# Folding a state-space transform over mirrored tokens: half the matmuls, a new storage order, and a new instruction order

## The chip, the cores and the metric

The kernel runs on one core of a Trainium2 chip. The metric is the device time of one execution in microseconds (us); lower is better. A program of this kind is written by hand down to the semaphores: five engines run their own instruction lists at the same time and wait for each other only where the code says so. They are TensorE (PE in the profile, with its weight loads as PEld), VectorE (DVE), ScalarE (ACT), GpSimd (POOL) and SyncE (SP), which here only issues DMA transfers.

## The reference, cut to what matters

The input is x of shape (4, 512, 128) and a context of 77 tokens. Four batches pass through four layers:

- a cross attention with 16 heads (softmax over 77 keys), added to x;
- a mixture of 8 experts, each 128 to 512 to 128 with relu, of which the two best per token are weighted and added (the kernel computes all 8 and weighs them);
- a text block: for each token the 32 largest of 77 scores in each of 4 heads, a softmax over them, then a FiLM modulation of the normed input (`xn * a + b`), a state-space convolution, a second modulation, a residual sum and a gelu network 128 to 512 to 128 with layer norms around it;
- an int8-style quantised matmul 128 to 128, added to its input.

The convolution is what the change rewrites. In the reference each 256-token half of a batch is convolved with a kernel K of 256 taps by way of a Fourier transform of length 512, and the second half also receives what the first half leaves over:

```
Kf = jnp.fft.rfft(K, n=n, axis=-1)
xf = jnp.fft.rfft(x, n=n, axis=1)
y = jnp.fft.irfft(xf * Kf.T[None], n=n, axis=1)[:, :L]
return y + x * D_skip
```

(The reference convolves over the whole sequence; the kernel splits it into two blocks of 256 tokens with the filter spectra of both.)

## The kernel before, in words

A batch is 4 tiles of 128 tokens (on 128 partitions) by 128 features. The work is cut into named steps such as `("moe_up", b, (h, e, c))`. Steps belong to streams: H the attention head, E the expert matmuls, C their accumulation, U and T the text block, O and Z what follows the text block, K the computation of the state-space filter, F and M set-up, W `warm` steps (matmuls whose result nobody reads, four records in the trace for each step of two matmuls). The text string `ORDER` (lines 235 to 249) merges the streams: `E3` means the next three steps of E. Every engine walks the same merged list and issues its own part of every step, so that string alone sets the order of each engine's instructions, and also of SyncE's transfers. `plan()` (396) expands it. A matmul result of most steps lands in one of four `side` banks of PSUM, taken in turn (`place_fills`, 439); experts have their own four banks.

Experts are the bulk: 16 units per batch (2 halves of tokens, 8 experts), each with 4 up matmuls of 256 columns (line 1015), 4 relu evictions on ScalarE (1286), 8 down matmuls of 128 columns (1027), and one accumulation on VectorE (`moe_add`, 1539).

The steps around the change, per batch b:

- `ln_stats`, `ln_aggr`, `ln_apply` for "text0" and "text1": layer norm of a half batch. Statistics on VectorE (1440, 1446), then GpSimd adds epsilon and raises to the power -1/2 (1917, 1921), then VectorE applies it, one instruction per tile (1457). Other norms ("ffn", "out", "quant" for b < 3) are applied by ScalarE instead (1237); for these GpSimd also computes minus mean times scale (1919, 1925). `on_act` (211) decides.
- `norm_T` (863), `text_q` (1043), `topk`: TensorE transposes and projects, then VectorE finds the 32 largest of 77 in four rounds per tile, each round four `max` (1553) and four `match_replace` (1568). `topw`, `topz`, `topn`, `topv` form the softmax weights; `am_T` and `film` (1071) turn them into the modulation.
- `film` ends on GpSimd (2002, 2004), a multiply and an add per tile, except for tiles 2 and 3 of the last batch, where VectorE does it (1595, 1597). The result is the tile `XM[:, i]`.
- `dft`: TensorE multiplies cosine and sine tables `FW` with `XM`. Contraction is over 128 tokens, so a block of 256 tokens takes two passes. For b < 3 both blocks of a batch share one call with 256 columns: 8 matmuls (line 1095, two records each in the trace). For the last batch each block has its own call with 128 columns: 8 matmuls (1085).
- `spectrum`: 14 VectorE instructions multiply with the filter spectrum (1655 to 1674; for the last batch 1606 to 1645). ScalarE first copies the result of `dft` to SBUF for b < 3 (1326).
- `idft`: the way back, 8 matmuls over table `FI` (1111), then VectorE multiplies with the second modulation out of PSUM (1684; 1680 for the last batch). `s4_out` (1691) and `s4_add` (1695) finish the residual.
- `ffn_up` (1120), gelu on ScalarE (1331), `ffn_down` (1132), norms, `quant_*`. In the last batch all of this runs by half batches.

The filter itself is made once at the start (`kgen_*`), with its own transform `kgen_dft` by the same loop as `dft` and corrections in `kgen_spec` (1878).

SyncE's first `smax_T` step (824 to 842) sends the row maxima of the attention scores to where the score matmuls read them, and then issues the expert weights W1 and W2 in 8 transfers of 512 KB, followed by the other tables and batches 1 to 3 of x.

Of the kernel before, what the change touches and what calls it, by code (L numbers as in the profile page):

```python
# [7 lines left out]
ALU = mybir.AluOpType  # L8
# [6 lines left out]
P = 128  # L15
# [41 lines left out]
C_COLS = [("ident", 128), ("sign", 1), ("cosrad", 1), ("sinrad", 1), ("cosoff", 1), ("sinoff", 1), ("p1sign", 1), ("cvec", CC), ("avec", CA),  # L57
# [153 lines left out]
def on_act(b, i):  # L211

    return (b < LAST and i in ("ffn", "out", "quant"))
# [22 lines left out]
H2 S M H S K H2 K H F K H F W M F3 K2 H K H5 K H K5 H W K2 W2 H5 W K H2 K H2 K4 W K2 H2 W H2 W H5 K2 W K2 H4 K3 H3 W4  # L236
H K2 W H E2 H E2 H E6 H2 E2 H3 K5 E4 H C H2 K E5 C H E4 K E3 H E2 C E3 K4 H3 E2 C K2 C E10 C E C E H2 E2 H E4 C U2 H
E3 H U E3 H U E4 C U E3 H3 E3 C H T E C H2 T3 H E H3 T E2 H E H4 E2 C T2 H4 T E2 H3 T3 E H E3 H E8 H2 C E C U E H2 T4
E H E C H3 E H2 E3 H T E C T E H E2 H E3 T E4 H U2 H2 C E2 U2 H2 E C U E3 H E2 T E C E2 T3 E7 H2 E C T H E2 H C U E4 H
E3 H T E3 C E5 H3 C E T2 H T2 E T E2 H2 T C T2 E H3 T6 E H2 E2 H4 E C H3 T E H E2 T U H E H O H U2 O E U E4 C U H E3 U  # L240
H3 T E H O E7 O2 C O2 C H E T E3 T E2 T2 E O E T C E2 H E T E H C H T H E H2 E2 T O E C H E2 C O T U2 E2 U H3 T E U H
E T2 E T U T2 E5 C T E2 H E3 H2 T2 O3 H T2 E H E C E2 T E2 T E4 C E2 T5 H O E3 T E T E C E2 C T2 O E H O U T E7 C E4
T3 H T C E3 O H E2 T E H T E O2 C E6 T E O2 H E2 O U2 O E H2 E2 H U O E O H3 U H2 C E O H C E3 C U H5 E2 T2 O2 T2 H3 O
H E2 O2 T H2 E2 H E3 C E3 C H E3 H3 O H E3 C E3 O E2 T4 E C H E O E C U4 T2 E2 O U E2 H2 U O E T E2 H3 O H T6 E5 H E3
H C E C O E2 U T3 E4 T2 E5 C E3 T E5 T C T2 O E C E3 O2 T2 E2 T E2 T E T C E2 C T E4 T O2 T3 E9 T2 O C O E O2 E O T U
E2 C E O U3 E4 C O E U E4 T2 O2 E5 C O C O E12 O T C T2 O C T4 E T E3 T O E2 U C2 U2 T U O U T U T7 O3 T3 O T5 U T3 Z3
T2 W T2 Z2 T Z T Z T O Z W O T Z T Z3 O5 Z2 O Z W2 Z2 O2 W Z2 O2 Z O2 Z2 W4 Z W O2 Z3 O W O W O Z W2 O Z O Z2 O Z2 O Z
O Z
# [190 lines left out]
def place_fills(order):  # L439
# [13 lines left out]
    for kind, b, i in order:  # L453
# [6 lines left out]
        for what, key in hold_fills(kind, b, i):  # L460
# [15 lines left out]
         + [("ks", 0), ("ks", 1), "kd", "kd0", "spec"])  # L476
# [14 lines left out]
def recurrent_layers(nc, x, w1, w2, wpack, vpack, cpack, rpack, gpack, r2pack, xpack, vctx, dftf, dfti, b2, tmask, vmask, out):  # L491
# [10 lines left out]
    with ExitStack() as ctx:  # L502
# [35 lines left out]
        FI = sb("FI", [P, 4, 2 * P])  # L538
# [191 lines left out]
        film_mul, xm_ready = sem("film_mul"), sem("xm_ready")  # L730
        y_a = sem("y_a")
        s4_a, s4_ready = sem("s4_a"), sem("s4_ready")
# [60 lines left out]
        def _(sp):  # L793
# [19 lines left out]
            for kind, b, i in order:  # L813
# [5 lines left out]
                if kind == "q_split":  # L819
                    for ready, piece, rows in (((q_hi, 0, (0, 3, 5)),), ((q_mid, 1, (1, 4)), (q_low, 2, (2,))))[i]:  # L820
                        sp.wait_ge(ready, b + 1)
                        for p in rows:
                            sp.dma_start(QA[PROWS * p:PROWS * (p + 1), :, :], Q3[:, piece, :]).then_inc(q_spread, 16)
                if kind == "smax_T":
# [7 lines left out]
                if kind == "smax_T" and b == 0:  # L832

                    for n in range(4):
                        sp.dma_start(W1[:, 2 * n:2 * n + 2, :], w1[2 * n:2 * n + 2].rearrange("e p h -> p e h")).then_inc(w1_in[n], 16)
                        sp.dma_start(W2[:, 2 * n:2 * n + 2, :, :].rearrange("p e c d -> p (e c) d"),
                                     w2[2 * n:2 * n + 2].rearrange("e (c p) d -> p (e c) d", p=P)).then_inc(w2_in[n], 16)
# [1304 lines left out]
```

## Time and profile before

| what | value |
|---|---|
| time, median of 3 | 492.82 us (492.7 to 493.01) |
| the profiled execution, its own time | 493.03 us |
| its span, first to last instruction | 491.2 us |
| mean granted clock of TensorE | 0.956 of full speed |
| TensorE busy | 445.7 us (91%), 3009 matmul records |
| VectorE busy | 367.9 us (75%) |
| ScalarE busy | 274.9 us (56%) |
| GpSimd busy | 145.8 us (30%) |
| chain that ended last | PE 81%, DVE 9%, ACT 5%, issue 3% |

The span has three parts. Until 78.55 us set-up, the first batch's attention and the filter alternate between engines. From there to 425.55 us expert matmuls run without pause. What remains of the last text block, the last state-space block and the quantised matmul follows, and there TensorE has gaps again. "Issue" in the chain is time in which an engine waited for nothing that the profile shows.

### The profile page before, as it was taken

What the parts mean: (1) busy time and instruction counts of PE and PEld (TensorE: products, weight loads), DVE (VectorE), ACT (ScalarE), POOL (GpSimd) and SP (SyncE); (2) the same over time, 40 slices, a digit from 0 to 9 for tenths busy, and PEclk for the clock granted to TensorE, in tenths of its full rate; (3) what the DMA queues carried; (4) which work ended last, traced back from release to release, by engine and by line L of the source; (5) the groups of instructions that cost most, each with busy time, mean ns of one, the idle gap of its engine ahead of it and who ended that gap; (6) DMA issues with size and microseconds to landing.
All of it is one profiled execution on the core that took longest, in us unless ns stands there. A gap on an engine that the chain in (4) does not pass through costs nothing.

```text
span 491.2 us, 9274 instructions
## 1 busy us (share of the span) xinstructions
PE 445.7 (91%) x3009; PEld 366.1 (75%) x3009; DVE 367.9 (75%) x1643; ACT 274.9 (56%) x592; POOL 145.8 (30%) x292
## 2 busy tenths in 40 slices
PE   4745989999999999999999999999999999957885
PEld 3323567989869888679978898779889889745674
DVE  5599858746577756849976995795576879889957
ACT  4545974864565465654676566636666543844040
POOL 5930221310211420142143543113263241363122
PEclk9855989999999999999999999999999999996999
DMA  7614910004000030000000200000000000000000
GB/s 205 85 32 144 349 53 2 1 13 53 3 3 1 1 65 2 5 1 1 1 1 25 43 1 4 21 2 1 1 1 1 1 23 2 0 3 0 22 1 21
DMA packets 16180, 14.70 MB, mean 30 GB/s; under 512 B 1211, under 2 KB 14275, under 8 KB 16132
## 3 DMA queue, kind: packets, MB, share of 16 engines
q1 hardware_dynamic: 16132, 14.11, 12.3%
q8 instruction: 24, 0.39, 0.3%
q14 instruction: 24, 0.20, 0.1%
HBM read 8.79 MB, written 1.05 MB: 20 GB/s over the span
## 4 chain that ended last, share of the span: by engine, by line
PE 81%; DVE 9%; ACT 5%; issue 3%; POOL 1%; DMA 1%; DVEq 0%; ACTq 0%; POOLq 0%
PE moe_y L1027 23%; PE moe_h L1015 23%; PE side L1132 3%; PE side L1095 3%; PE moe_h L1037 3%; PE side L1071 2%; PE side L1111 2%; PE side L1120 2%; PE side L863 2%; PE side L1154 2%; PE side L1051 2%; PE side L963 2%; PE side L965 2%; PE side L941 1%; PE side L925 1%
## 5 line engine op out<-in xcount | busy, mean ns | idle before, releaser
L1286 ACT ACTIVATE HT<-moe_h,W 128x256 f32<-128x256 f32 x256 | 114.9, 472 | 77.5 <-PE moe_h L1015 77.1
L1027 PEld LDWEIGHTS moe_y<-W,HT 128*128 128x128 f32 x1024 | 132.0, 192 | 9.8 <-issue 4.4
L1015 PE MATMUL moe_h<-xnT_moe,W 128*128 128x256 f32 x512 | 136.7, 382 | 1.6 <-ACT xnT_moe L1207 0.8
L1027 PE MATMUL moe_y<-W,HT 128*128 128x128 f32 x1024 | 134.7, 275 | 0.0
L1015 PEld LDWEIGHTS moe_h<-xnT_moe,W 128*128 128x128 f32 x512 | 87.5, 191 | 14.5 <-issue 5.8
L1539 DVE SCALAR_TENSOR_TENSOR X<-moe_y,RW,X 128x128 f32<-128x128 f32 x128 | 38.3, 341 | 16.7 <-PE moe_y L1027 15.8
L1568 DVE MATCH_REPLACE8 area<-TOP,area 128x77 f32<-128x77 f32 x192 | 40.6, 224 | 0.0
L1553 DVE MAX8 TOP<-area 128x8 f32<-128x77 f32 x192 | 31.2, 225 | 0.0
L1037 PE MATMUL moe_h<-W 128*128 128x256 f32 x112 | 30.0, 419 | 0.0
L1037 PEld LDWEIGHTS moe_h<-W 128*128 128x128 f32 x112 | 23.3, 214 | 6.6 <-issue 3.2
L1266 ACT ACTIVATE PT<-side 128x512 f32<-128x512 f32 x40 | 22.6, 595 | 7.7 <-PE side L941 4.0
L1475 DVE TENSOR_REDUCE mx<-side 128x6 f32<-128x462 f32 (+1 forms) x48 | 24.8, 578 | 2.7 <-PE side L925 2.4
L1984 POOL TENSOR_TENSOR TZ<-TZ,TM 128x4 f32<-128x4 f32 x14 | 2.8, 201 | 58.9 <-DVE TZ L1583 58.9
L1553 DVE MAX8 TOP<-side 128x8 f32<-128x77 f32 x64 | 10.8, 230 | 11.6 <-PE side L1052 11.5
L1071 PE MATMUL side<-FF,AMT 78*128 78x512 f32 x32 | 17.7, 636 | 1.1 <-ACT AMT L1310 1.1
L2002 POOL TENSOR_TENSOR area<-area 128x128 f32<-128x128 f32 x14 | 6.4, 455 | 40.6 <-ACT area L1319 40.6
L1300 ACT ACTIVATE area<-area 128x308 f32<-128x308 f32 x16 | 7.3, 457 | 18.8 <-DVE area L1561 18.8
L925 PE MATMUL side<-KM,QA 96*128 96x154 bf16 x128 | 13.6, 254 | 3.1 <-ACT FF L1196 3.1
L1132 PEld LDWEIGHTS side<-V,area 128*128 128x128 f32 x128 | 14.8, 192 | 1.4 <-issue 1.4
L1132 PE MATMUL side<-V,area 128*128 128x128 f32 x128 | 15.2, 276 | 0.7 <-ACT area L1331 0.7
L2062 POOL TENSOR_TENSOR area<-area,C 128x512 f32<-128x512 f32 x4 | 4.2, 1056 | 38.6 <-PE side L1154 32.5
L941 PE MATMUL side<-QA,KM 128*128 128x512 bf16 x32 | 11.3, 387 | 4.7 <-issue 4.6
(367 smaller groups left out, 838.2 us busy)
## 6 DMA issues: line engine op xcount, KB each, us to landing
W<-in_w SPq DMA_DIRECT2D x8, 512.0 KB, 7.9
QA<-Q SPq DMA_DIRECT2D x24, 128.0 KB, 3.9
X<-in_x SPq DMA_DIRECT2D x4, 256.0 KB, 7.3
KM<-area SPq DMA_DIRECT2D x6, 160.0 KB, 6.2
out_dram<-FO SPq DMA_DIRECT2D x3, 256.0 KB, 2.6
V<-in_vpack SPq DMA_DIRECT2D x1, 579.0 KB, 10.1
area<-in_gpack SPq DMA_DIRECT2D x1, 576.0 KB, 8.4
FW<-in_dftf SPq DMA_DIRECT2D x1, 512.0 KB, 7.8
```

The costliest lines, as they stand in the source:

```text
L925: mm = pe.matmul(dst[:, o:o + 2 * NK], QA[0:ZROWS, j, i * P:(i + 1) * P], KM[0:ZROWS, j, b, 0:2 * NK], start=True, stop=True)
L1015: pe.matmul(moe_h[n % 2][:, 0:HS], W1[:, e, c * P:(c + 1) * P], xnT_moe[:, b % 2, h * HS:(h + 1) * HS], start=True, stop=True).then_inc(mo ...
L1027: mm = pe.matmul(moe_y[m % 2][:, t * P:(t + 1) * P], HT[:, m % 2, c, t * P:(t + 1) * P], W2[:, e, c, :], start=(c == 0), stop=(c == HC - 1))
L1037: pe.matmul(moe_h[n % 2][:, 0:HS], W[:, 0:P], W[:, 0:HS], start=True, stop=True)
L1071: pe.matmul(dst[:], AMT[:, i % 2, :], FF[:, b, :], start=True, stop=True).then_inc(full, 1)
L1132: mm = pe.matmul(dst[:, t * P:(t + 1) * P], GL[:, c, o * P:(o + 1) * P], vc("w2f")[:, c * D:(c + 1) * D], start=(c == 0), stop=(c == HC - 1))
L1266: act.activation(PT[:, i % NPT, :], src[:], ACT.Exp).then_inc(read, 1)
L1286: act.activation(HT[:, m % 2, c, :], moe_h[n % 2][:, 0:HS], ACT.Relu, bias=wc("b1")[:, e * HC + c:e * HC + c + 1]).then_inc(moe_h_ready, 1)
L1475: dve.tensor_reduce(mx[:, i, :].rearrange("p (u j) -> p j u", u=2)[:, 3 * n:3 * n + pairs, :], src[:, 0:heads * NK].rearrange("p (j u k) - ...
L1539: ins = dve.scalar_tensor_tensor(X[:, b, t, :], moe_y[m % 2][:, k * P:(k + 1) * P], RW[:, b % 2, t, e:e + 1], X[:, b, t, :], ALU.mult, ALU ...
L1553: dve.max(TOP[:, a, h, r, :], s).then_inc(top_max, 1)
L1568: dve.match_replace(TW[:, h, :], TOP[:, a, h, r, :], s, PICKED)\
```

## The change

**Fold.** With frequencies taken at tokens shifted by half a step (m + 0.5), the cosine row of token 255-m equals that of token m for even frequencies and is its negative for odd ones; for sines it is the other way round. So the transform of 256 tokens needs only the sum and the difference of tokens m and 255-m, each with 128 tokens on the partitions. To bring the partners to the same partition, the host stores the second tile of each block in reverse (`tokens`), for x, the mask and the output. A new helper makes sum and difference on the engine that has just done `film`:

```
+        def fold(eng, b, r):
+            first, second, both = XM[:, HT_ * r, :], XM[:, HT_ * r + 1, :], XS[:, r, :]
+            eng.wait_ge(xm_ready, T * b + HT_ * (r + 1))
+            eng.tensor_tensor(both, first, second, ALU.add).then_inc(fold_ready, 1)
+            eng.wait_ge(fold_ready, 4 * b + 2 * r + 1)
+            eng.tensor_tensor(second, first, second, ALU.subtract).then_inc(fold_ready, 1)
```

Frequencies are sorted, even first and odd after, in all tables. `dft` is now 4 matmuls, each started and stopped alone:

```
+                if kind == "dft":
+                    outs = [free_for(pe, kind, b, i, n) for n in range(2)]
                     blocks = slice(0, NB) if b < LAST else slice(i, i + 1)
                     w = len(range(NB)[blocks]) * D
+                    pe.wait_ge(fold_ready, 4 * b + 2 * blocks.stop)
+                    for n in range(2):
+                        dst, full = outs[n]
+                        for q in range(2):
+                            src = XS[:, blocks, :] if n == q else XM[:, 1::2, :][:, blocks, :]
+                            mm = pe.matmul(dst[:, q * w:(q + 1) * w], FX[:, 2 * n + q, :], src, start=True, stop=True)
+                        mm.then_inc(full, 1)
```

`kgen_dft` keeps its 8 matmuls over `FW`; in `kgen_spec` two instructions with the sign column become four plain adds and subtracts of half the width.

**Way back.** For b < 3 `idft` is 4 matmuls that give an even part and an odd part. ScalarE copies the odd part to `YE`, VectorE adds and subtracts, then multiplies all four tiles in one instruction:

```
+                if kind == "idft" and b < LAST:
+                    dst, full = free_for(pe, kind, b, i)
+                    for y, c, o in ((YR, 0, 0), (YR, 1, 1), (YI, 0, 1), (YI, 1, 0)):
+                        pe.wait_ge(y_a, 12 * b + (10 if y is YR else 12))
+                        mm = pe.matmul(dst[:, o * 2 * D:(o + 1) * 2 * D], FX[:, 4 + (2 if y is YI else 0) + c, :], y[:, c, :, :],
+                                       start=(y is YR and c == 0), stop=(y is YI and c == 1))
+                    mm.then_inc(full, 1)
...
+                    act.activation(YE[:].rearrange("p k d -> p (k d)"), src[:, 2 * D:4 * D], ACT.Copy).then_inc(odd_ready, 1)
...
+                    dve.wait_ge(odd_ready, b + 1)
+                    dve.tensor_tensor(Y2[:, 0::2, :], even, YE[:], ALU.add).then_inc(s4_fold, 1)
+                    dve.tensor_tensor(Y2[:, 1::2, :], even, YE[:], ALU.subtract).then_inc(read, 1)
...
+                    dve.tensor_tensor(Y2[:], Y2[:], FCD[:, b % 2, :, 0:D], ALU.mult).then_inc(s4_fold, 1)
```

In the last batch `idft` keeps 8 matmuls of 128 columns per half (with tables that hold the signs), and one multiply.

**Text norms.** `on_act` now returns true for "text0" and "text1" in all four batches, so their `ln_apply` moves from VectorE to ScalarE, and GpSimd gains two instructions per half.

```
-    return (b < LAST and i in ("ffn", "out", "quant"))
+    return i in TEXT or (b < LAST and i in ("ffn", "out", "quant"))
```

**Transfers.** The 8 transfers of W1 and W2 are issued in the first batch's second `q_split` step instead of in `smax_T`, thus ahead of the row maxima. Table `FI` (512 KB) becomes `FX` (640 KB).

**Order.** `ORDER` is a new string over the same steps. Around the places that the prediction speaks of it reads, expanded:

```
first scores, before: smax_T  kgen_rnd kgen_rot kgen_sin kgen_exp kgen_ang  score.0  warm kgen_rnd kgen_rot warm warm  score.1 to 4
first scores, after:  kgen_rnd kgen_rot  smax_T warm kgen_sin kgen_exp kgen_ang  score.0 to 4  kgen_rnd kgen_rot warm
end of the experts, before: ... moe_down(last unit) moe_add x2, text1 norm, topk.1 round 2, ffn_up.2, norm_T text1, film.0, text_q.1,
                            topk.1 round 3, topw..topv, topk.2 rounds 0 and 1, ffn_down.2, ln_stats out
end of the experts, after:  ... topk.1 round 0, moe_down, ffn_up.2, topk.1 rounds 1 and 2, moe_down(last unit) moe_add x2, text1 norm,
                            film.0, topk.1 round 3, topw, ffn_down.2, norm_T text1, ln_stats out, topz..topv, text_q.1, topk.2 rounds 0 and 1
```

(`topk.1` is tile 1 of the last batch, and so on; `ffn_up.2` belongs to batch 2.)

## Rows read from the trace of the kernel before

**Rows 1.** Windows: stretch, length, busy us (count) of each engine, granted clock, DMA share, GB/s.
```profile
400.00:420.00 20.00, 20.00 (x126) 18.24 (x124) 18.79 (x85) 9.22 (x23) 3.04 (x8) 1.00 0.01 1
```

**Rows 2.** Waits of TensorE, 80 to 430 us: total us, times, longest.
```profile
PE moe_h L1015 <- ACT HT L1286: 0.7, 1, 0.7
```

**Rows 3.** The chain that ended last, up to the first expert matmul: start us, us, what.
```profile
39.43 4.58 issue
44.59 4.87 PE moe_h L1037 x12
...
55.08 2.14 PE side L1154 x64
...
78.55 1.10 PE moe_h L1015 x4
```

**Rows 4.** The same chain, expert stretch and its end.
```profile
217.50 3.45 PE side L1095 x16
...
406.81 3.45 PE side L1111 x16
...
423.76 1.79 PE moe_y L1027 x16
425.55 3.44 PE side L1120 x8
...
429.44 0.93 PE side L1071 x2
...
432.37 3.58 PE side L1132 x32
```

**Rows 5.** Timeline of VectorE after the experts: start, us, instruction, count [idle before].
```profile
432.41 0.68 DVE L1553 MAX8 TOP<-side 128x8 f32<-128x77 f32 x4 [0.90 <-PE side L1052]
...
435.98 0.69 DVE L1701 TENSOR_TENSOR area<-side,area 128x512 f32<-128x512 f32 x1
...
437.90 0.63 DVE L1553 MAX8 TOP<-area 128x8 f32<-128x77 f32 x4
...
458.31 0.29 DVE L1597 TENSOR_TENSOR area<-area,side 128x128 f32<-128x128 f32 x1
458.65 1.12 DVE L1737 SCALAR_TENSOR_TENSOR FO<-side,qa,rbc 128x128 f32<-128x128 f32 x4
460.04 0.42 DVE L1632 TENSOR_TENSOR area<-side,KR 128x256 f32<-128x256 f32 x1 [0.27 <-PE side L1085]
```

**Rows 6.** Timelines: two norms on VectorE, and GpSimd beside the first.
```profile
94.42 3.46 DVE L1457 TENSOR_SCALAR xn_head<-X,mv_attn,rstd_attn 128x128 f32<-128x128 f32 x4 [0.91 <-POOL rstd_attn L1921]
...
398.54 0.60 DVE L1457 TENSOR_SCALAR area<-X,mv_text,rstd_text 128x128 f32<-128x128 f32 x2 [2.21 <-POOL rstd_text L1921]
...
95.36 1.92 POOL L2063 TENSOR_TENSOR area<-area,C 128x1024 f32<-128x1024 f32 x1
```

**Rows 7.** Groups by line and shape: busy us, mean ns | idle before.
```profile
L1237 ACT ACTIVATE xn_out<-area,nmu_out,rstd_out 128x128 f32<-128x128 f32 x12 | 4.9, 481 | 1.5 <-POOL nmu_out L1925 1.5
L2002 POOL TENSOR_TENSOR area<-area 128x128 f32<-128x128 f32 x14 | 6.4, 455 | 40.6 <-ACT area L1319 40.6
```

**Rows 8.** The chain at the last batch's second transform.
```profile
458.61 1.41 PE side L1085 x12
```

**Rows 9.** Windows of two microseconds around the first scores, columns as in rows 1.
```profile
46.00:48.00 2.00, 2.00 (x6) 1.53 (x5) 2.00 (x5) 1.99 (x3) 0.00 (x0) 0.50 1.09 287
...
50.00:52.00 2.00, 1.00 (x13) 0.29 (x12) 2.00 (x4) 1.98 (x5) 0.00 (x0) 1.00 1.08 352
```

**Rows 10.** Timeline of VectorE: the maxima's low part, and the next filter step after rotation.
```profile
40.15 0.68 DVE L1481 TENSOR_TENSOR xT_head<-side,xT_head 16x512 bf16<-16x512 f32 x1 [0.15 <-ACT xT_head L1259]
...
44.65 0.69 DVE L1842 TENSOR_TENSOR area<-area,C 128x512 f32<-128x512 f32 x1
```

**Rows 11.** Timeline of SyncE: the last pieces of q.
```profile
25.86 1.89 SPq L823 DMA_DIRECT2D QA<-Q  x3
```

**Rows 12.** Timeline of ScalarE in the expert stretch: two relus.
```profile
412.49 0.91 ACT L1286 ACTIVATE HT<-moe_h,W 128x256 f32<-128x256 f32 x2 [0.85 <-PE moe_h L1015]
```

More of the change, by code:

```diff
@@ L1071, in _ @@
                     pe.matmul(dst[:], AMT[:, i % 2, :], FF[:, b, :], start=True, stop=True).then_inc(full, 1)
[L1072 to L1073 removed]
+                if kind == "kgen_dft":
                     outs = [free_for(pe, kind, b, i, n) for n in range(2)]
[L1075 to L1077 removed]
+                    pe.wait_ge(g_pool, GP["skip"])
+                    pe.wait_ge(dft_in, 32)
                     for k in range(2):
[L1080 to L1091 removed]
                         for n in range(2):
@@ L1096, in _ @@
                                                FW[:, k, (2 * n + q) * P:(2 * n + q + 1) * P],
-                                               src[:, k::2, :], start=(k + q == 0), stop=(k + q == 2))
+                                               KT[:, k::2, :], start=(k + q == 0), stop=(k + q == 2))
                             if k == 1:
                                 mm.then_inc(full, 1)
-                if kind == "idft":
-                    dst, full = free_for(pe, kind, b, i)
+                if kind == "dft":
+                    outs = [free_for(pe, kind, b, i, n) for n in range(2)]
@@ L1102, in _ @@
                     blocks = slice(0, NB) if b < LAST else slice(i, i + 1)
                     w = len(range(NB)[blocks]) * D
-                    for r in range(4):
-                        y = (YR if r < 2 else YI)[:, r % 2, blocks, :]
-                        if b < LAST:
-                            pe.wait_ge(y_a, 12 * b + (10 if r < 2 else 12))
-                        else:
-                            pe.wait_ge(y_a, 12 * b + (7, 15)[i] + (r >= 2))
-                        for half in range(2):
-                            mm = pe.matmul(dst[:, half * w:(half + 1) * w], FI[:, r, half * P:(half + 1) * P], y,
-                                           start=(r + half == 0), stop=(r + half == 4))
+                    pe.wait_ge(fold_ready, 4 * b + 2 * blocks.stop)
@@ new lines, in _ @@
+                if kind == "idft" and b == LAST:
+                    dst, full = free_for(pe, kind, b, i)
+                    for n, (y, c, near, far) in enumerate(((YR, 0, 4, 4), (YR, 1, 5, 8), (YI, 0, 6, 9), (YI, 1, 7, 7))):
+                        pe.wait_ge(y_a, 12 * b + (7, 15)[i] + (y is YI))
+                        for t, w in enumerate((near, far)):
+                            mm = pe.matmul(dst[:, t * D:(t + 1) * D], FX[:, w, :], y[:, c, i:i + 1, :],
+                                           start=(n + t == 0), stop=(n + t == 4))
```

118 lines of the change are left out of this document (59 added, 59 removed).

## The prediction

> **What bounds the kernel now.** The shares of busy time say only that TensorE is the fullest engine, 91% by the table above. The windows say where: in the expert stretch TensorE has no gap, and late in it VectorE is nearly full as well, 18.79 of 20 us [rows 1]. The waits of TensorE between 80 and 430 us are a single one of 0.7 us [rows 2]. So from the first expert matmul at 78.55 us [rows 3] to the end of the last at 423.76 + 1.79 = 425.55 us [rows 4] the time is the sum of TensorE's instructions, and what is taken out there shortens it, as long as the others keep up. Behind it VectorE takes over: its timeline from 432.41 to 460.04 us shows few gaps [rows 5]. Call 425.55 us E. The question is how much of a saving ahead of E survives to the end.
>
> **The transforms ahead of E.** A `dft` or `idft` for two blocks is 8 matmuls in 16 records, 3.45 us on the chain, all of it TensorE [rows 4] (three pieces of either line have this length). The new calls have 4 matmuls of the same 256 columns: 1.72 us each. The six calls of batches 0 to 2 give 6 x 1.725 = 10.35 us. `kgen_dft` stays. E moves by -10.35.
>
> **The ffn_up of batch 2** (3.44 us, starting right at E [rows 4]) now stands in the table ahead of the last expert unit: +3.44. E becomes 425.55 - 10.35 + 3.44 = 418.6 us. The 3.44 isn't lost, it leaves the tail.
>
> **From E to the tail.** Before, VectorE began the search in tile 2 at 432.41, 6.86 us after E [rows 5], because the transposition of text1 stood behind `ffn_up` on TensorE. After, it stands behind `film` (0.93) and `ffn_down` (3.58) [rows 4], at E + 4.5. From the end of `ffn_up` at 428.99 to the search took 3.4 us with 0.93 of `film` inside, so 2.5 to 3.4 remain; I take 3.1, since evictions of `film` stood in between too. The search starts at E + 7.6: +0.75. But what VectorE did from 435.98 to 437.90 behind `ffn_down` (add, statistics; 1.92 us) and 0.13 us of waiting for it fit into the pause ahead of E + 7.6, so all that follows comes 2.05 earlier. This needs one round of tile 1's search to be done ahead of E, as the table has it: the first two rounds of tile 2 with their subtraction take 435.98 - 432.41 = 3.57 us [rows 5], so a round is about 1.5.
>
> **Does VectorE keep up ahead of E?** From the first search of batch 3 to E the new table leaves TensorE about 14.3 us of matmuls and VectorE about 13.8 us (seven rounds, three accumulations, softmax sums), an estimate from rounds of 1.5 and the other rows. That is tight; if it is late, up to one round of 1.5 us spills past E. The text norm leaves VectorE, -0.6 [rows 6]; the new `idft` does its multiply by itself, +0.7 (nearest row the 0.69 of L1701 [rows 5]). These cancel.
>
> **Waits that are new.** (a) `dft` waits for the fold: two GpSimd instructions behind the last `film`, 2 x 0.455 = 0.9 us [rows 7], three times ahead of E. (b) `idft` of batches 0 to 2 makes ScalarE wait for TensorE in program order, and behind it stand the relus that free the expert banks. (c) The text norm on ScalarE waits for GpSimd's chain, and its two applications cost ScalarE 2 x 0.481 = 0.96 us [rows 7], eight times; the relus leave it 0.85 us idle a pair [rows 12]. All three are hidden where the table has expert matmuls between cause and effect, which it has for most (some 3.8 us between the last `film` and `dft` of batch 2). Bounds: nothing, or 3 x 0.9 for the folds and as much again for the rest, 5.4. Nearest is the one stop of 0.7 us, from a table just as dense [rows 2]: +0.7.
>
> **Fold against VectorE.** A norm of two tiles takes VectorE 0.60 us, one of four 3.46 us while GpSimd has a 1.92 us instruction beside it [rows 6]: VectorE stands until GpSimd is done. The fold adds 14 GpSimd instructions of 0.455 us, 6.4 in all [rows 7]. Twelve fall where VectorE has room, two in the tail where it has none: 0 to 0.9 us, 6.4 at worst, less than nothing where a removed norm would have been caught. I take +0.4.
> The Trainium skill (SBUF — State Buffer, "Who interferes with whom") says that not only VectorE's two-port modes but also its instructions with two SBUF inputs are shut out for the whole of a GpSimd instruction that reads SBUF. By it the spectrum and the residual sums are exposed as well, and the sum would take the 6.4 rather than the 0.4. For the norm the trace agrees: 3.46 us [rows 6].
>
> **The last batch.** The first half's `dft` hides behind VectorE. The second is on the path: after the last `film` add (458.31 + 0.29 = 458.60) VectorE spent 1.12 us on `FO` while TensorE did the last 12 of 16 records in 1.41, and waited 0.27 [rows 5, 8]. Now two folds of 0.29 and their waits, 0.62, come first, then 8 records, 0.94 us plus 0.14 to start, beside the same 1.12. From the add to the spectrum: 0.62 + 1.14 = 1.76 instead of 1.44: +0.3. Bounds: 0, if `FO` hid it, and 0.6. The final quantisation is in a new order: the first half's norm comes ahead of the second half's statistics (0.60 [rows 6]), and in return its shift is done while the second waits. 0 to 0.6; I take +0.2.
>
> **The head.** TensorE waited 4.58 us for the row maxima, then ran 12 records of warm steps, 4.87 us, between the first score and the second [rows 3], at half clock (0.50, 1.2 GHz); the full clock (1.00, 2.4 GHz) was there from 50 us on [rows 9]. In the new table the filter's rounding and rotation (what stands between 40.83 and 44.65 us [rows 10]) go ahead of the maxima on VectorE: +3.8. The warm steps between the scores are gone: -4.87. That is up to -1.0 for the exponentials, but ScalarE was full with the filter at the time, 1.99 of 2 us [rows 9]; I let 0.3 through. Against it: TensorE has done less when the scores start, so the full clock may come later. If it comes after the first filter matmuls (2.14 us at full clock [rows 3]), they take 2.1 longer, and the attention products ahead of them one more: +3.2. I take -0.3.
> The weights now precede the maxima on SyncE's queue. They go out from 25.86 + 1.89 = 27.75 us [rows 11]; 8 x 512 KB at 352 GB/s [rows 9] are 11.9 us, to 39.7, and the maxima were ready at 40.83 [rows 10] and will be later. No cost.
>
> **Sum.** In the order of the parts: -10.35 + 3.44 + 0.75 - 2.05 + 0.7 + 0.4 + 0.3 + 0.2 - 0.3 = -6.9. (At the first search of tile 2 it stands at -6.2, behind `ffn_down`'s add at -8.2, and waits, folds and head give 1.3 back.) The profiled execution took 493.03 us (span 491.2 and 1.8 around it), which gives 486.1; the median shown is 0.2 lower, so 485.9 us.
>
> **Rivals.**
> 1. *All of it arrives.* VectorE's pauses behind E shrink along (2.21 us was one of them for a text norm [rows 6], and that wait is now ScalarE's). 492.8 - 10.35 = 482.5. Against it: the searches stay as they are, and each waits for the one before.
> 2. *The full clock comes late in the head*: +3.2 instead of -0.3, 489.4. For it: the half clock lasted until the warm steps that go [rows 3, 9]. Against it: one step stands ahead of the first score and one behind the fifth.
> 3. *GpSimd shuts VectorE out* where it counts: half of the 6.4 us, and the late round of 1.5: 485.9 + 2.8 + 1.5 = 490.2. For it: rows 6 and 13.8 us of work in 14.3. Against it: most folds fall where VectorE pauses.
> 4. *Slower: ScalarE is held by the text norms.* It reaches the norm right after the aggregation and waits out GpSimd's chain, 2.21 us for VectorE in one case [rows 6], plus 0.96 of its own, less the 0.85 of slack [rows 12]: TensorE stops 2.3 us at eight places, 18 us: 504. It decides from 6.9 / 8 = 0.9 us a place. Against it: the norms of ffn, out and quant already go this way, nine of them, with one stop of 0.7 us in all [rows 2].
> 5. *The matmuls don't get half as long*, as each now starts and stops its own bank: 485.9 + 10.35 = 496.2. Nothing in 16 records of one length speaks for it.
>
> **Chances.** Forecast (484.3 to 487.5) 0.50, rival 1 0.17, rival 2 0.13, rival 3 0.12, rival 4 0.06, rival 5 0.02. The range takes the forecast's own and reaches into 1, 2 and 3: 482.3 to 490.3. 0.2%, 1 us, is about what a measurement can tell from no change; with rivals 4 and 5 above it the chances are faster 0.91, within 0.02, slower 0.07.
>
> **What would show it.** The L1095 and L1111 calls as 8 records in 1.72 us; hardly a wait of TensorE between first and last expert matmul; E near 418; the search of tile 2 at E + 7.6 with `ffn_down`'s add ahead of it; the last spectrum 1.8 us behind the last film add; first expert matmul near 78. It is wrong if TensorE's waits in the expert stretch exceed 2 us, if E is later than 420, if the head ends after 80, or if VectorE shows new gaps behind E.

## The result, and the profile after

The changed kernel took 488.59 us (median of 4 runs, 488.32 to 488.94) beside 492.91 us for the kernel before on the same chip: ratio 0.9909, 95% interval 0.9892 to 0.9927. It is 0.9% faster, 4.3 us. The forecast was 485.9 us, 6.9 less than before, so more than a third of the forecast gain did not come. The time lies within the stated range (482.3 to 490.3), but outside the forecast's own part of it (484.3 to 487.5), on the side of rivals 2 and 3. The profiled execution took 488.94 us, with a span of 487.2 us (491.2 before). Its busy time, from the page (engine, busy us, share, instructions):

```profile
PE 439.3 (90%) x2945; PEld 355.6 (73%) x2945; DVE 366.5 (75%) x1634; ACT 280.4 (58%) x611; POOL 156.5 (32%) x322
```

The expert stretch, as one window from the first expert matmul to E, the end of the last, and the window of [rows 1] (stretch, length, busy us and count of each engine, clock, DMA share, GB/s):

```profile
79.35:421.91 342.56, 340.57 (x2375) 287.85 (x2375) 252.96 (x1238) 215.31 (x486) 103.17 (x223) 1.00 0.06 10
...
400.00:420.00 20.00, 20.00 (x121) 16.70 (x120) 16.65 (x99) 13.27 (x29) 4.43 (x9) 1.00 0.00 1
```

TensorE is still full; VectorE has come down from 18.79 to 16.65 of 20 us and ScalarE gone up from 9.22 to 13.27. The waits of TensorE between 80 and 430 us, which answer [rows 2] (the two of 0.6 lie behind E):

```profile
PE side L1064 <- ACT qs L1280: 1.0, 1, 1.0
PE side L1056 <- ACT area L1228: 0.6, 1, 0.6
PE side L1064 <- ACT area L1301: 0.6, 1, 0.6
PE moe_y L1040 <- DVE X L1555: 0.5, 1, 0.5
```

The chain that ended last (start, us, what): an inverse transform, then ffn_up ahead of the last expert unit, its end, and what TensorE does to the first search of tile 2, as in [rows 4, 5]:

```profile
398.83 1.73 PE side L1114 x8
...
416.58 3.44 PE side L1131 x8
...
420.12 1.79 PE moe_y L1040 x16
421.91 0.86 PE side L1084 x2
422.77 3.57 PE side L1143 x32
...
429.29 0.04 DVE TOP L1569
...
453.07 0.30 DVE XS L789
453.38 0.02 issue
453.40 0.30 DVE area L791
453.70 0.14 issue
453.84 1.27 PE side L1108 x8
455.10 3.29 PE side L1122 x16
...
458.42 0.44 DVE area L1697
```

Read off these rows, with those of before, the 4.0 us between the two spans divide so:

| piece | before | after | difference | forecast |
|---|---|---|---|---|
| to the first expert matmul | 78.55 | 79.35 | +0.80 | -0.3 |
| expert stretch, to E | 347.00 | 342.56 | -4.44 | -6.2 |
| E to the first search of tile 2 | 6.86 | 7.38 | +0.52 | +0.75 |
| search to the end of the last film add | 26.19 | 23.76 | -2.43 | -2.05 |
| film add to the multiply behind the last idft | 4.20 | 5.37 | +1.17 | +0.3 |
| from there to the end | 28.4 | 28.8 | +0.4 | +0.2 |

The 0.4 us for the folds against VectorE had no single place in the forecast. Three pieces are off: the stretch by 1.8, the head by 1.1, the last transforms by 0.9.

### The profile page after: what moved, and what is told of

Same layout as the page of the kernel before. It is cut to its first block, busy times and chain, and to the rows that moved or that the text cites. A ratio compares the mean times of both kernels' runs of the same rounds, so it can differ in the third digit from the quotient of the medians.

```text
span 487.2 us, 9206 instructions
## 1 busy us (share of the span) xinstructions
PE 439.3 (90%) x2945; PEld 355.6 (73%) x2945; DVE 366.5 (75%) x1634; ACT 280.4 (58%) x611; POOL 156.5 (32%) x322
## 4 chain that ended last, share of the span: by engine, by line
PE 79%; DVE 10%; ACT 4%; issue 4%; POOL 2%; DMA 1%; DVEq 0%; POOLq 0%; ACTq 0%
PE moe_y L1040 24%; PE moe_h L1028 23%; PE side L1143 3%; PE side L1084 2%; PE side L876 2%; PE side L1131 2%; PE side L1165 2%; PE side L1064 2%; PE side L954 2%; PE side L976 2%; PE side L978 2%; PE side L938 1%; DVE area L1584 1%; PE side L1108 1%; PE moe_h L1050 1%
## 5 line engine op out<-in xcount | busy, mean ns | idle before, releaser
L1040 PEld LDWEIGHTS moe_y<-W,HT 128*128 128x128 f32 x1024 | 132.0, 192 | 9.6 <-issue 4.4
L1040 PE MATMUL moe_y<-W,HT 128*128 128x128 f32 x1024 | 134.5, 276 | 0.5 <-DVE X L1555 0.5
L1050 PE MATMUL moe_h<-W 128*128 128x256 f32 x112 | 28.7, 402 | 0.0
L1050 PEld LDWEIGHTS moe_h<-W 128*128 128x128 f32 x112 | 21.4, 201 | 4.7 <-issue 2.2
```

The source lines that it names most:

```text
L1040: mm = pe.matmul(moe_y[m % 2][:, t * P:(t + 1) * P], HT[:, m % 2, c, t * P:(t + 1) * P], W2[:, e, c, :], start=(c == 0), stop=(c == HC - 1))
L1050: pe.matmul(moe_h[n % 2][:, 0:HS], W[:, 0:P], W[:, 0:HS], start=True, stop=True)
```

## The experiments

The change has three parts that can be set one by one: the folded transforms, the new order of work, and the text norms on ScalarE. A fourth, the place of the expert weights' transfers, was not set by itself: it is the new one where the new transforms stand in the new order (also in the eighth experiment) and the old one in all others. The theory was that the transforms carry the gain, that the order moves work about, and that the norms are worth nothing. The rival was that the order carries it. The first three kernels put that to the test; the fourth is about the clock in the last batch.

The changed kernel was not run again beside the experiments. The kernel before took 492.91 us beside it and 493.58 to 494.13 us beside them, so an experiment and the changed kernel compare only to 1 or 2 us, whether by their times or by their ratios; smaller differences are read from the traces.

### The transforms alone

```diff
 def on_act(b, i):
-    return i in TEXT or (b < LAST and i in ("ffn", "out", "quant"))
+    return (b < LAST and i in ("ffn", "out", "quant"))
 ORDER = """
-H2 S M H S K H2 K H K F2 H M W2 F3 K3 H6 ...
+H2 S M H S K H2 K H K F H K F W M F3 K2 ...
...
```

(a diff to the changed kernel; the expert weights' transfers go back to smax_T too)

> The folded transforms alone: the changed kernel's folds, halved transforms and reversed second tile, but the order of work, the text norms (VectorE) and the place of the expert weights' transfers of the kernel before. Theory A (the transforms carry the whole gain, the new order only moves ffn_up of batch 2 ahead of the last expert and gives about as much back behind it): E, the end of the last expert matmul, moves from 425.55 by -10.35 plus new waits of 1 to 3 us, to 416 to 418; the first search of tile 2 follows at E + 6.9, and VectorE behind it is as before or with one more us; about 486 to 489, ratio 0.987 to 0.992. Rival B (the old order has nothing to hide the folds, so that the savings come back as waits of TensorE in the expert stretch): waits of TensorE between first and last expert matmul above 5 us, E at 420 or later, 491 to 494.

It took 498.83 us, ratio 1.0083 (1.0058 to 1.0109): slower than before, and neither theory's number. E is at 430.29. The stretch is 2.3 us longer than before with all of its transforms half as long. Waits of TensorE, 80 to 440 us, and the window of the stretch and two short ones in it:

```profile
PE side L1107 <- POOL area L792: 3.8, 2, 2.0
PE moe_y L1039 <- DVE X L1554: 3.0, 2, 2.0
PE side L990 <- DVE xn_head L1503: 1.0, 1, 1.0
```

```profile
80.99:430.29 349.30, 340.59 (x2366) 288.78 (x2367) 257.86 (x1244) 208.21 (x468) 98.56 (x208) 0.99 0.06 10
...
399.70:403.10 3.40, 3.40 (x11) 2.67 (x10) 2.85 (x8) 1.25 (x3) 2.82 (x8) 0.51 0.02 5
416.80:420.20 3.40, 3.40 (x14) 3.03 (x13) 2.43 (x20) 0.95 (x2) 1.54 (x4) 0.50 0.01 2
```

TensorE idles 349.30 - 340.59 = 8.7 us where it idled 0.86: the old order calls dft right behind film, so it stands and waits for GpSimd's fold, and it calls two accumulations too soon. And it pays twice: right after a stop of 2.01 us (at 399.2) and one of 1.98 (at 415.7) the granted clock was at 1.2 GHz for 3.4 us each, in which TensorE was full. At 2.4 GHz that work takes half, so the two cost another 3.4 us. The rival named this place and was too mild. The profile is that of the slowest of the six runs (495.48 to 499.43).

### The order alone

```diff
 ORDER = """
-H2 S M H S K H2 K H K F H K F W M F3 K2 ...
+H2 S M H S K H2 K H K F2 H M W2 F3 K3 H6 ...
...
```

(a diff to the kernel before)

> The kernel before with the new order of work and nothing else. Theory A: no matmul is gone; TensorE keeps its 10.35 us of the long transforms, ffn_up (3.44) stands ahead of E, so E near 429 to 430; the search of tile 2 at E + 7.4, ffn_down's add ahead of it (-2.05 behind), the head up to 1 us later: 492.8 + 3.44 + 0.5 - 2.4 + 0.9, so 493 to 496, ratio 1.000 to 1.006. Rival B (the order is the gain): 489 to 491.

504.88 us, ratio 1.0218 (1.0197 to 1.0239); E at 438.53, where 429 to 430 was expected. The stretch grew by 12.06 us, from 347.00 to 359.06. 3.44 of it is ffn_up; TensorE was busy for 351.52 us, 1.9 more than ffn_up explains (no run takes that apart), and idle for 7.5, 6.7 more than before. Most of the idle time has a name. The stretch, and waits of TensorE, 80 to 440 us:

```profile
79.47:438.53 359.06, 351.52 (x2423) 296.41 (x2423) 255.08 (x1247) 209.26 (x469) 94.71 (x197) 1.00 0.06 10
...
PE side L862 <- DVE area L1456: 5.5, 3, 3.0
```

L862 is the transposition of a text norm, L1456 VectorE's norm. The theory had no such wait, and fell here.

### The whole change without the ScalarE norms

```diff
 def on_act(b, i):
-    return i in TEXT or (b < LAST and i in ("ffn", "out", "quant"))
+    return (b < LAST and i in ("ffn", "out", "quant"))
```

> The changed kernel with the application of the text norms back on VectorE (before: ScalarE in the changed kernel). Theory A: it matters little, since both engines have room in the expert stretch; behind E VectorE has 0.6 us more per norm for one or two of them: 488.6 to 489.8, 0 to +1.2 against the changed kernel. Rival C (the norms on ScalarE take back part of the gain by holding the relus and evictions there): faster than the changed kernel by 0.5 to 2 us, with TensorE's idle time in the expert stretch down from 1.99 us.

497.26 us, ratio 1.0080 (1.0055 to 1.0104), some 8.5 us above the changed kernel. Neither theory A nor rival C had this. One line of the change, costed at nothing in the prediction, decides between 0.9% faster and 0.8% slower. The six runs spread from 495.12 to 499.43 us, and the profile is that of the fastest, so it shows the least of the loss. The stretch:

```profile
77.63:428.71 351.08, 341.58 (x2375) 287.12 (x2375) 256.69 (x1252) 210.68 (x472) 101.04 (x209) 1.00 0.06 10
```

9.5 us of idle time against 1.99. The timelines show one of its stops, first of VectorE and TensorE here (start, us, instruction, count [idle before <- what ended it]):

```profile
127.62 0.69 DVE L1902 COPY KI<-side 128x512 f32<-128x512 f32 x1 [0.17 <-PE side L1093]
128.23 0.48 DVE L1906 TENSOR_TENSOR KR<-KR 128x128 f32<-128x128 f32 x2
...
129.88 0.27 DVE L1912 MEMSET KI<- 1x256 f32 x1
130.08 0.40 DVE L1473 TENSOR_SCALAR area<-X,mv_text,rstd_text 128x128 f32<-128x128 f32 x2
...
130.63 0.41 PE L876 MATMUL side<-C,area 128*128 128x128 f32 x2 [3.04 <-DVE area L1473]
```

and then ScalarE at the same place in the changed kernel:

```profile
125.59 0.86 ACT L1248 ACTIVATE area<-X,nmu_text,rstd_text 128x128 f32<-128x128 f32 x2
129.54 0.38 ACT L1228 ACTIVATE area<-side 128x256 f32<-128x256 f32 x1 [3.08 <-PE side L876]
```

The new order has the evictions of kgen_dft ahead of the text norm on VectorE. They can't start before kgen_dft's matmuls end, so a norm of 0.4 us whose operands had long been there comes behind them and TensorE stops 3.04 us for its transposition. On ScalarE it is done before kgen_dft ends. Three more stops (0.99, 0.99 and 1.51 us, L876 <- DVE area L1473) are of the same line. The 0.6 us that the move takes off VectorE is the least of it; what counts is which queue the norm stands in.

### Two more warm steps at the end

```diff
-... O Z W3 T Z T Z T O Z T Z3 O5 ...
+... O Z W4 T Z T Z T O Z T W Z3 O5 ...
```

> The changed kernel with two more warm steps on TensorE in the last batch, one behind the third that is there and one behind the last film. In the changed kernel the granted clock fell to 1.2 GHz at 454.69 us and came back at 458.11, after TensorE had stood idle much of 446 to 454, so the last dft (8 records) took 1.27 us and the last idft 3.29 us for 16 records, against 1.95 for the latter in the kernel before. Theory D (1.17 us between the last film add and the multiply behind the last idft are the clock's): full clock there, idft back to about 1.95 us, 0.9 to 1.3 us faster than the changed kernel: 487.3 to 487.9. Rival: the new warm steps delay the dft by as much as they give (up to 1.2 us of their own in TensorE's queue), or the clock falls elsewhere: 488.3 to 489.8.

487.69 us (487.12 to 488.13), ratio 0.9870 (0.9851 to 0.9890): 0.9 us below the changed kernel by the times, 1.9 by the ratios. These alone would not show the effect, as the eleventh experiment, without the new steps, took 487.71 us. The traces do. First the window of the changed kernel around the last transforms, then of this one:

```profile
454.00:458.00 4.00, 4.00 (x23) 4.00 (x23) 3.39 (x11) 0.00 (x0) 1.27 (x1) 0.59 0.24 69
```

```profile
454.00:458.00 4.00, 3.55 (x32) 3.39 (x32) 3.93 (x13) 0.00 (x0) 1.27 (x1) 1.00 0.27 72
```

With the clock at full speed 32 records fit where 23 did, VectorE is full again, and film add to multiply takes 452.62 to 456.96 = 4.34 us, against 5.37 in the changed kernel and 4.20 before. So of the +1.17 us all but 0.14 was the clock. In the changed kernel the three warm steps stood together from 444.5 to 447.2, and TensorE was then idle for a good part of the time up to 454.

### The norms alone, and the two other pairs

The next three complete the table. Each is the one line of on_act on a kernel shown above: on the kernel before, on the order alone, on the transforms alone.

> The kernel before with one edit: the two instructions that apply each text norm are ScalarE's. Theory F (the move pays because the new order puts other VectorE work, such as the 2.5 us behind kgen_dft, ahead of a text norm whose transposition TensorE soon asks for; in the old order nothing of the kind stood there and TensorE waited 0.7 us in all): no stop to remove, so -1 to +1 against the kernel before. Rival G (ScalarE's norm is simply the better place, whatever the order): 3 us or more faster. Rival H (in the old order ScalarE is held in front of the relus by the norm, as the prediction's fourth rival says): 3 us or more slower, with relus late in TensorE's waits.

504.90 us, ratio 1.0218 (1.0183 to 1.0252). Theory F expected no change and fell; rival H, the mechanism of the prediction's fourth rival, is what happened. Its timeline of ScalarE behind the last expert (E at 430.66):

```profile
433.60 0.88 ACT L1237 ACTIVATE area<-X,nmu_text,rstd_text 128x128 f32<-128x128 f32 x2 [3.14 <-POOL nmu_text L1925]
434.49 1.28 ACT L1331 ACT_TABLE_LOAD   x1
435.79 2.42 ACT L1331 ACTIVATE area<-side,V 128x512 f32<-128x512 f32 x4
438.08 0.40 ACT L1217 ACTIVATE area<-side 128x256 f32<-128x256 f32 x1
```

In the old order the evictions of ffn_up, with the load of their table, stood behind the text norm. With the norm on VectorE they ran while GpSimd worked on the variance: before, the load was at 425.36 and L1217 at 429.61. Now ScalarE stands 3.14 us at the norm first and then does 3.7 us of this work before the eviction that the search waits for. The tail behind E is 71.9 us instead of 65.6. Inside the stretch TensorE waited 4.1 us in three stops for ScalarE's norms, and idled 5.6 us in all.

> The new order and the norms on ScalarE, with the long transforms (16 records, 3.45 us) of the kernel before. The order alone took 504.88 us, E at 438.54, with 5.5 + 1.5 + 1.4 us of TensorE's waits for a norm of VectorE. Theory F: these stops go as they went between the third experiment and the changed kernel (there 8.6 us): 504.9 - 8.6 = 496.3, and then what is left to the changed kernel's 488.6 is the transforms, 7.7 of the 10.35 that their matmuls take. Rival: only part of the stops goes, since the long transforms shift everything: 499 to 502.

496.65 us, ratio 1.0059 (1.0038 to 1.0079), as theory F had it (496.3). The stretch:

```profile
77.19:430.10 352.91, 350.35 (x2417) 296.60 (x2423) 249.94 (x1233) 214.25 (x483) 96.80 (x211) 1.00 0.06 10
```

This is the number to hold against the changed kernel, which differs from it by the transforms and by the place of the weights' transfers, for which no TensorE instruction in the stretch waits in either: 352.91 - 342.56 = 10.35 us, the 6 x 1.725 of the prediction. By the windows 9.78 of it is TensorE's busy time and 0.57 idle time. But this trace lacks the records of six matmuls in the stretch (x2417 beside x2423 weight loads), and 0.36 of the 0.57 is idle time just where two of them, of the scores, are missing. So at least 10.1 us of it is work; that the sum agrees to the hundredth is chance, as the times of one kernel spread by more.

> The folded transforms and the norms on ScalarE, in the order of the kernel before. The transforms alone took 498.83 us; TensorE waited 3.8 + 0.8 us for the fold in front of dft, and 3.0 us in front of moe_y for VectorE's accumulation. Theory I (the old order calls dft too soon behind film, so that the fold's latency stands bare; the norms have no part in it): 496.5 to 499, the waits for the fold unchanged at 3.8 and only the 3.0 smaller. Rival G (the norms alone carry it, the order is not needed): 487 to 490.

508.03 us, ratio 1.0286 (1.0252 to 1.0320), the slowest of all. The waits for the fold are unchanged at 3.8 us and the 3.0 in front of moe_y too; the norms added 4.1 us in the stretch, and in the tail (73.2 us) the same stop as above. Neither theory saw that.

The eight combinations, with times as medians and TensorE's idle time in the stretch:

| transforms | order | norms | ratio to before | stretch, us | idle, us | tail behind E, us |
|---|---|---|---|---|---|---|
| | | | 1 | 347.00 | 0.86 | 65.6 |
| x | | | 1.0083 | 349.30 | 8.7 | 67.3 |
| | x | | 1.0218 | 359.06 | 7.5 | 64.5 |
| | | x | 1.0218 | 351.66 | 5.6 | 71.9 |
| x | x | | 1.0080 | 351.08 | 9.5 | 64.6 |
| x | | x | 1.0286 | 353.23 | 13.5 | 73.2 |
| | x | x | 1.0059 | 352.91 | 2.6 | 64.0 |
| x | x | x | 0.9909 | 342.56 | 2.0 | 65.3 |

Any one part alone makes the kernel slower, any two do, and the three together make it faster. The two rows with both transforms and order have the transfers in their new place as well. The traces show no gain from that: with the clock's rise at the same time the first expert matmul stands at 79.47 us with the order alone and at 79.35 in the changed kernel, and at 77.19 with order and norms against 77.63 in the whole change without the norms.

### The old head

The changed kernel with the order of before up to the first expert matmul.

> The changed kernel with the order of the kernel before up to the first expert matmul (row maxima first, four warm steps between the first scores, the filter's rounding and rotation behind them, the second rotation behind the first experts), the new order from there. The first expert matmul was at 78.55 us before and between 76.85 and 79.44 in the four profiles of the new head. Theory J (the two heads are worth the same, and the spread between profiles is when the clock rises): first expert matmul at 77 to 79.5, time within 1 us of the changed kernel, 488 to 489.6. Rival K (the new head costs the 0.9 us seen): 487.4 to 487.8 and the first expert matmul near 78.5. Rival L (the old head costs more here, as the transforms' shorter matmuls warm less): first expert matmul beyond 80, 490 or more.

490.54 us (489.91 to 491.07), ratio 0.9933 (0.9907 to 0.9958). That is outside J's band for the time and short of L's mark for the head: its first expert matmul is at 79.44 us, 0.1 later than the changed kernel's, and the stretch 0.9 longer (343.44). (In the four profiles that the expectation speaks of, the first expert matmul is at 77.63 to 79.47 us.) The new head is worth 1.2 us by the ratios and 2.0 by the times, though the two intervals just overlap. The profile shows 0.9 us, all of it in the stretch, where the old head still has the filter's second rotation to do; that this is the cause is likely and not shown.

### Warm steps in the head

```diff
-H2 S M H S K H2 K H K F2 H M W2 F3 K3 H6 K3 H W K3 H5 ...
+H2 S M H S K H2 K H K F2 H M W2 F3 K3 H6 K3 H W K3 W3 H5 ...
```

(to the kernel with two more warm steps at the end; the tenth experiment adds four further ones ahead, three before setup_rhs and one before the first smax)

> The kernel of the fourth experiment (the changed kernel with two more warm steps in the last batch, 487.69 us) with three more warm steps of TensorE in the head, where it waits 6.4 us ahead of the first score (42.78 to 49.22 us in the fourth experiment's profile). At 1.2 GHz a step takes some 1.7 us, so the three fit. In that profile the clock came back to 2.4 GHz at 55.14 us, and some 6 us of TensorE's work on the chain from 49.2 on ran at 1.2 GHz. Theory M (the head waits for the clock here): full clock by about 50 us, 1.5 to 3 us less to the first expert matmul, 484.7 to 486.2. Rival N (the chain behind the scores is ScalarE's and GpSimd's, 63 to 77 us): the clock comes earlier and the first expert matmul moves by under 0.7 us, 487 to 487.7.

> As the ninth experiment, with four more warm steps ahead of it: three in TensorE's pause of 4.5 us from 25.2 us, one ahead of the first matmul for the row maxima. Theory M: the clock no longer falls at 28 us, or comes back earlier still, and the 1.0 us transposition of the maxima, the second score and more run at 2.4 GHz: 0.3 to 1 us less than the ninth. Rival N or a delay by the steps themselves (they stand in TensorE's queue ahead of the filter's setup and the maxima's matmuls): as the ninth, or up to 1.5 us more.

The ninth took 486.95 us (486.65 to 488.34), ratio 0.9855 (0.9835 to 0.9874); the tenth 485.61 us (485.23 to 486.67), ratio 0.9823 (0.9803 to 0.9842). In the ninth the clock rose at 45.8 instead of 55.1 us, as theory M had it, but the first expert matmul moved only from 78.84 to 78.26 (rival N for the head; the time lies between the bands of M and N). The windows show why; the changed kernel's first, then the tenth's, and then the first filter matmuls (L1165) in the changed kernel and in the ninth:

```profile
40.00:55.00 15.00, 7.71 (x24) 3.52 (x28) 15.00 (x23) 10.27 (x14) 0.00 (x0) 0.50 0.73 227
```

```profile
40.00:55.00 15.00, 11.34 (x50) 6.41 (x50) 15.00 (x23) 10.72 (x15) 0.00 (x0) 0.83 0.73 228
```

```profile
57.44 2.20 PE L1165 MATMUL side<-area 128*32 128x16 f32 x64
...
55.91 2.20 PE L1165 MATMUL side<-area 128*32 128x16 f32 x64 [0.74 <-DVE area L1898]
```

TensorE gets through twice the records, but VectorE has no gap from 40 to 55 us in either, nearly all of it the filter's tables. At half clock TensorE came to the filter matmuls last (57.44 us, 56.95 in the fourth experiment, VectorE's L1898 long done); at full clock it comes first and waits 0.74 us for VectorE. So the clock gives 1.0 us here and no more. Half of that goes again a little later: GpSimd's product L2087 now runs beside VectorE's L1873 and takes 2.40 us instead of 1.9, L1873 1.59 instead of 0.75. The tenth's profile shows no more than the ninth's (first expert matmul at 78.17, E 420.74 and 420.81), and it is that kernel's slowest run; where its other three runs, 485.2 to 485.8, gain the last microsecond, no trace here shows. It is the fastest kernel of this study, 1.8% below before. Against the changed kernel it is 0.9% by the ratios and 0.6% by the times, and 0.4% (2.1 us) below the eleventh experiment, which was run beside it and is the changed kernel with a little more for GpSimd to do.

### Each fold's first step twice

```diff
+            if b < LAST:
+                eng.tensor_tensor(both, first, second, ALU.add).then_inc(fold_ready, 1)
+                eng.wait_ge(fold_ready, n + 1)
```

> The changed kernel with the first instruction of each fold of batches 0 to 2 done twice on GpSimd: 6 instructions of about 0.475 us more, 2.9 us of GpSimd in all, and each dft called for at least 0.5 us later. Theory P (the new order hides the folds: dft's only wait on a fold is the 0.8 us in the last batch, and VectorE is not held by it): 0 to +0.5 us against the changed kernel, waits of dft in the expert stretch still nothing. Rival Q (GpSimd holds VectorE off through the port they share, or the fold ends just in time): +1.5 to +3 us, VectorE or TensorE with that much more idle time in the stretch.

487.71 us (486.64 to 488.67), ratio 0.9861 (0.9840 to 0.9882): no slower than the changed kernel. (Its ratio is 0.5% better with more work to do, which says how far such a comparison can be trusted.) The stretch:

```profile
79.06:421.64 342.58, 340.63 (x2375) 287.51 (x2375) 253.28 (x1238) 215.18 (x486) 106.35 (x229) 1.00 0.06 10
```

GpSimd works 3.2 us more and VectorE shows 0.3 more, the length of the stretch is the same within 0.02 us, and no dft waits. Theory P. In the new order the folds of batches 0 to 2 have slack, half a microsecond each at least. The rule that the prediction took from the Trainium skill (SBUF — State Buffer, "Who interferes with whom") is about VectorE's instructions with two SBUF inputs, and this run hardly tests it. Beside the folds VectorE ran above all `max`, `match_replace`, `moe_add` and statistics, which take one tensor from SBUF. The one instruction with two beside a fold was `topw`'s at 187.59 us (0.48 us), and that fold took 0.63 us instead of 0.46, which agrees with the rule.

### The norms on ScalarE except the last batch's

```diff
-    return (b < LAST and i in ("ffn", "out", "quant"))
+    return b < LAST and (i in TEXT or i in ("ffn", "out", "quant"))
```

(a diff to the kernel before)

> The fifth experiment (the kernel before with the text norms on ScalarE, 504.90 us) with the norms of the last batch left on VectorE. Theory R (half of that loss is one norm: behind the last expert ScalarE stands in its program order at the text norm until 433.60 us, and the table load and the evictions of ffn_up, 1.28 + 4 x 0.7 us, and those of the text queries come after it, so the search of tile 2 starts 6 us late; the tail behind E was 71.9 us there and 65.6 in the kernel before): tail back at 65.3 to 66, stretch as in the fifth (351.7 us, TensorE's waits for ScalarE's norms about 4 us), 498 to 499.5. Rival (the tail's loss is the clock's or comes from batch 2's norms): tail still above 68 us, 501 or more.

497.89 us (497.4 to 498.51), ratio 1.0079 (1.0048 to 1.0110), with a tail of 65.7 us. Theory R: 6.2 us of the 11 that the norms cost in the old order is one norm in front of one table load. The stretch was better than expected, 350.01 us with 2.5 us of waits for ScalarE's norms: the third stop of the fifth experiment, 1.5 us at 405, was also the last batch's.

## Why the prediction was right, and where it was not

The direction and the bound hold: TensorE's sum decides the stretch, and the transforms give their -10.35, as order and norms against the whole change show. Of the signs that the prediction named, the calls of 8 records in 1.73 us and the search at E + 7.4 with ffn_down's add ahead of it are there, and TensorE's idle time in the stretch, 1.99 us, is just short of the 2 us that it called wrong. Two signs that it called wrong did come: E at 421.9, later than 420, and a new gap of VectorE behind E, 1.03 us in front of the multiply behind the last idft. The time is within the range because the range reached into the rivals, and three terms missed in the same direction.

**The expert stretch: waits and the moved ffn_up, mis-sized.** The prediction put +3.44 and +0.7 beside the -10.35. Order and norms together made the stretch 352.91 - 347.00 = 5.91 us longer, not 4.14: 3.44 for ffn_up and 2.47 for other busy and idle time of TensorE, by the windows 0.77 and 1.70, with at least 0.36 of the idle time being work without a record. Against the forecast's +0.7 the whole change has 342.56 - (347.00 - 10.35 + 3.44) = +2.47. The part that is busy time is seen, but no run took it apart; 0.24 of it is kgen_dft, 3.69 us instead of 3.45. Of the idle time 0.96 is one wait for ScalarE in front of L1064 and 0.54 one for VectorE's accumulation in front of L1040.

**The text norm: costed as a wash, and the step that should have been a condition.** "The text norm leaves VectorE, -0.6 ... These cancel" gave the right sum for the wrong reason. The move is worth 8.5 us within the new order (8.2 with the long transforms) and costs 11 us within the old (9.2 with the folded ones). The prediction looked at the load of the two engines; what decides is what stands ahead of the norm in each engine's queue. For the same reason the fourth rival, "ScalarE is held by the text norms", was real and not an accident: the old order pays for it at four places, and the new one avoids them. It got its chance of 0.06 from the record of the norms already on ScalarE, whose places were another matter. It forecast 2.3 us at eight places; measured were 1.1 to 1.5 at three and 6 at one.

**The head, -0.3 forecast, +0.8 measured: partly the clock.** The second rival's mechanism was there: the half clock lasted to 55.3 us instead of 49.06, and score.0 came at 50.0. But the kernel before, at full clock from 49.06 on [rows 9], had another spell at half clock from 69.5 to 73.0, which the new head has not. And the new head by itself gives two values. Where the clock first rose near 16 us (two profiles), the first expert matmul was at 77.19 and 77.63; where it rose at 20 to 21.2 us (four profiles), at 78.84 to 79.47. With the old head it was at 78.55, 78.84 and 79.00 where the rise came at 14.9 to 15.8, and at 80.39 and 80.99 where it came at 20.4 and 20.9. So like against like the new head is 1 to 2 us faster, and the +0.8 compares an early rise with a late one; the eighth experiment's profile (79.44, rise at 22.2) does not fit this. That the early rise is the cause of the earlier end is not shown. The prediction also named the wrong engine beside TensorE: it held the gain back for ScalarE, but from 40 to 55 us of the kernel before VectorE was busy for 14.78 us and ScalarE for 11.14, and with the clock back early it is VectorE that TensorE waits for (the ninth experiment). What sets the time of the rise stays open: the work up to then is nearly the same.

**The last batch, +0.3 forecast, +1.17 measured.** The folds and their waits cost 0.14; the rest was the clock, as the fourth experiment's trace shows. The prediction looked at the clock in the head but not here, where the same change had moved the warm steps.

**From search to film, and the lock.** -2.05 forecast, -2.43 measured, with ffn_down's block in the pause as described. The +0.4 for GpSimd against VectorE found no place: half as many fold instructions again in batches 0 to 2 cost nothing.

## What to carry to other kernels

Where the order of work is written out by hand, price an instruction that changes engines by what stands ahead of it and behind it in both queues, not by its duration: here 0.9 us of ScalarE's time a norm was worth -8.5 us in one order and +11 in another. The parts of such a change are not additive, so neither a part's own trial nor the sum of the parts tells what the whole does; here, what was taken out of the full engine's work arrived in full only in an order that covered the rest. And a stop of the matmul engine should be counted with the clock behind it: look after each new gap, and after each moved warm step, at the granted clock of the next few microseconds.

## What the runs showed of the hardware that was not expected

- A stop of 2.0 us in a full stretch was twice followed by 3.4 us at 1.2 GHz (the transforms alone, at 399.7 and 416.8 us), while one of 3.04 us (the change without the ScalarE norms, at 130.6 us) was not. With transforms and norms a stop of 2.00 us (at 400.1) was followed by 6.8 us at 1.2 GHz from 401.5 on, and one of 1.97 us (at 419.2) by none. Why the one and not the other, no run here shows.
- The granted clock's first rise for more than 3.5 us came between 14.9 and 22.2 us among profiles whose work up to then is nearly the same, and with the same head the first expert matmul was up to 2.4 us later where the rise was late. A difference of a microsecond between two single profiles of such a head says nothing by itself.
- A table load on ScalarE took 1.28 us each time, as the Trainium skill says (ScalarE: Activation LUTs, "What ACT_TABLE_LOAD costs", about 1283 ns). What the load of ffn_up's gelu costs the kernel depends on its place: nothing to be seen at 425.36 us before, where ScalarE soon waited for TensorE again, and part of a 6 us delay at 434.49 in the kernel with the norms alone.
